# Last head of a two-layer attention kernel: last output weights in the other raw buffer, last context in two query halves, last weighing by three engines

### What does this kernel compute?

```python
xn = layernorm(x)
first = attention(xn)                                  # 16 heads of 8, rotary
xv = einsum('bsd,hedp->bshep', xn, v_w)
v = einsum('bshep,bshe->bhsp', xv, gate_v)             # top-2 gates, dense
att = softmax(q k^T * SCALE)
ctx = einsum('bhqk,bhkp->bqhp', att, v)
out = einsum('bshep,hepd->bsd', ctx[:, :, :, None, :] * gate_o[..., None], o_w)
x + first + out
```

### What does the change do?

The output weights of the last head are loaded into `raw_v`, which no more value weights need, and ScalarE rounds them after the maxima of the last head (`T`) instead of between the weighings of its value tiles 3 and 4. In the last step the output products of head 6 go ahead of the whole context of head 7, and that context is made in two halves of 128 queries, one in the usual bank and one in a score bank, each rounded by ScalarE and split by VectorE by itself. The last output products go by query tile and not by expert half. Of tile 0 VectorE weighs experts 0 to 3 and ScalarE 4 to 7; of tile 1 VectorE 0 to 5 and ScalarE 6 and 7, whose products have a bank of their own. GpSimd adds ScalarE's part, VectorE its own two running sums and, last, GpSimd's. New semaphores are left out below.

```diff
     if s == n:
-        return [*scores, post[0], post[1], products[0], post[2], *products[1:]]
+        return [*scores, *post, ("R", n, 0), ("R", n, 1)]
     v01, a0, m0, v23, a1, a2, m1, v45, a3, turn, v67, a4, v67b, a5 = second_layer_order(s + 1)
...
             a3, post[2], turn, products[1], v67, a4, products[2], v67b, a5, products[3]]
+
+
+FAR = [E2 // 2, E2 - 2]
...
             count(item)
+    for key in ("context", "far"):
+        st[key] = len(st)
     return d, st
...
     prod = sb(mid, "prod", [P, ACT_TILES, E2 // 2, P])
+    own_sum = prod[:, 1, 0:NQ, :]
+    far_sum = prod[:, 1, NQ:2 * NQ, :]
     part2, part1 = sb(mid, "part2", [P, BATCH, 2, P]), sb(mid, "part1", [P, BATCH, P])
...
     tokens_at = [psum[:, 6 * HALF:7 * HALF], pv]
+
+    def last_context(t):
+        return st_at(ST_AT["context"])[:, 0:P] if t else pv[:, 0:P]
...
         sp.wait_ge(prob_used, BEATS)
-        for h in range(H2):
+        for h in range(H2 - 1):
             wait(sp, wo_split, h)
...
                 sp.dma_start(raw_v[:, :], wv[h + 3]).then_inc(rv_loaded, 16)
+
+        sp.wait_ge(wv_split, H2)
+        sp.dma_start(raw_v[:, :], wo[H2 - 1]).then_inc(last_loaded, 16)
...
             pool.wait_ge(wo_hi_made, h + 1)
-            pool.tensor_tensor(wo_lo[h % 2][:, :], raw_o[:, :], wo_hi[h % 2][:, :], ALU.subtract).then_inc(wo_split, 1)
+            raw = raw_o if h + 1 < H2 else raw_v
+            pool.tensor_tensor(wo_lo[h % 2][:, :], raw[:, :], wo_hi[h % 2][:, :], ALU.subtract).then_inc(wo_split, 1)
...
                 add_parts(s + 1, 1)
+        pool.wait_ge(far_weighed, 1)
+        link(pool.tensor_tensor(prod[:, 0, 0:2, :], prod[:, 0, 0:2, :], prod[:, 0, 2:4, :], ALU.add))
+        pool.tensor_tensor(far_sum[:, 0, :], prod[:, 0, 0, :], prod[:, 0, 1, :], ALU.add).then_inc(far_summed, 1)
+        pool.wait_ge(far_weighed, 2)
+        pool.tensor_tensor(far_sum[:, 1, :], prod[:, 2, 0, :], prod[:, 2, 1, :], ALU.add).then_inc(far_summed, 1)
...
         def round_o(h):
-            act.wait_ge(ro_loaded, 16 * (h + 1))
+            if h + 1 < H2:
+                act.wait_ge(ro_loaded, 16 * (h + 1))
+            else:
+                act.wait_ge(last_loaded, 16)
             if h >= 2:
                 act.wait_ge(d_filled, D_AT["O", h - 2, 1] + 1)
-            act.activation(wo_hi[h % 2][:, :], raw_o[:, :], ACT.Copy).then_inc(wo_hi_made, 1)
+            raw = raw_o if h + 1 < H2 else raw_v
+            act.activation(wo_hi[h % 2][:, :], raw[:, :], ACT.Copy).then_inc(wo_hi_made, 1)
...
                     round_o(s)
-                if item == ("A", H2 - 1, ACT_TILES - 2):
-                    round_o(H2 - 1)
-                if item == ("R", s, NT // 2 - 1):
+                if item == ("R", s, NT // 2 - 1) and s + 1 < H2:
                     move_context(s)
                 beside([item])
+                if item == ("T", H2 - 1):
+                    round_o(H2 - 1)
+        for t in range(NQ):
+            act.wait_ge(half_turned, t + 1)
+            act.wait_ge(ctx_split, H2 - 1)
+            rows = slice(t * P, (t + 1) * P)
+            act.activation(ctx_hi[:, rows], last_context(t), ACT.Copy).then_inc(ctx_hi_made, 1)
+        act.wait_ge(d_freed, D_AT["N", H2 - 1] + 1)
+        for t in range(NQ):
+            n = D_AT["O", H2 - 1, t]
+            if t == 0:
+                act.wait_ge(d_filled, n + 1)
+                bank = d_at(n)[:, HALF:WIDE]
+            else:
+                act.wait_ge(st_filled, ST_AT["far"] + 1)
+                bank = st_at(ST_AT["far"])
+            for i, e in enumerate(range(FAR[t], E2)):
+                ins = act.activation(prod[:, 2 * t, i, :], bank[:, i * P:(i + 1) * P], ACT.Copy, scale=go[:, t, e:e + 1])
+            ins.then_inc(far_weighed, 1)
...
             return d_at(n)
-
-        def product_low_last(bank, l_hi, l_lo, r_hi, r_lo):
-
-            pe.matmul(bank, l_hi, r_hi, start=True, stop=False)
-            pe.matmul(bank, l_hi, r_lo, start=False, stop=False)
-            pe.wait_ge(ctx_split, H2)
-            return pe.matmul(bank, l_lo, r_hi, start=False, stop=True)
...
+        def context_half(t):
+
+            if t == 0:
+                pe.wait_ge(ctx_split, H2 - 1)
+                pe.wait_ge(v_summed, 2 * H2)
+                pe.wait_ge(d_freed, D_AT["V", H2 - 1, NT - 2, 1] + 1)
+                pe.wait_ge(st_freed, ST_AT["S", H2 - 1, NT // 2 - 1] + 1)
+            out = last_context(t)
+            if t:
+                fill("context")
+            for key in range(NT):
+                at = key % (NT // 2) * QS + t * P
+                ins = pe.matmul(out, v_f[(H2 - 1) % 2][:, key, :], prob[:, (2 * (H2 - 1) + key // (NT // 2)) % PROBS, at:at + P],
+                                start=key == 0, stop=key == NT - 1)
+            ins.then_inc(half_turned, 1)
+            if t:
+                pe.wait_ge(half_turned, 2)
+                pe.sem_inc(st_filled, 1)
+
         def context(s, k):
+            if s == H2 - 1:
+                return context_half(k)
             if k == 0:
...
         def outputs(h, half):
-            last = h == H2 - 1
+            if h == H2 - 1:
+                return last_outputs(half)
             if half == 0:
-                if last:
-                    pe.wait_ge(ctx_hi_made, h + 1)
-                else:
-                    pe.wait_ge(ctx_split, h + 1)
+                pe.wait_ge(ctx_split, h + 1)
                 pe.wait_ge(wo_split, h + 1)
...
                 rows = slice(t * P, (t + 1) * P)
-                ins = (product_low_last if last else product)(
-                    bank[:, t * HALF:(t + 1) * HALF], ctx_hi[:, rows], ctx_lo[:, rows], wo_hi[h % 2][:, cols],
-                    wo_lo[h % 2][:, cols])
+                ins = product(bank[:, t * HALF:(t + 1) * HALF], ctx_hi[:, rows], ctx_lo[:, rows], wo_hi[h % 2][:, cols],
+                              wo_lo[h % 2][:, cols])
             ins.then_inc(d_filled, 1)
+
+        def last_outputs(t):
+
+            h = H2 - 1
+            pe.wait_ge(ctx_split, h + t + 1)
+            if t == 0:
+                pe.wait_ge(wo_split, h + 1)
+            rows = slice(t * P, (t + 1) * P)
+            bank = room(D_AT["O", h, t])
+            mid = FAR[t] * P
+            for cols in (slice(0, HALF), slice(HALF, WIDE if t == 0 else mid)):
+                ins = product(bank[:, cols], ctx_hi[:, rows], ctx_lo[:, rows], wo_hi[h % 2][:, cols], wo_lo[h % 2][:, cols])
+                ins.then_inc(d_filled if cols.start else out_half, 1)
+            if t:
+                cols = slice(mid, WIDE)
+                product(fill("far")[:, 0:WIDE - mid], ctx_hi[:, rows], ctx_lo[:, rows], wo_hi[h % 2][:, cols],
+                        wo_lo[h % 2][:, cols]).then_inc(st_filled, 1)
...
+        def split_last(t):
+
+            rows = slice(t * P, (t + 1) * P)
+            dve.wait_ge(ctx_hi_made, H2 + t)
+            dve.tensor_tensor(ctx_lo[:, rows], last_context(t), ctx_hi[:, rows], ALU.subtract).then_inc(ctx_split, 1)
+
         def split_context(s):
...
+        def last_outputs(t):
+
+            n = D_AT["O", H2 - 1, t]
+            outs = [acc[:, t, :], own_sum[:, t, :]]
+            dve.wait_ge(out_half, t + 1)
+            for e in range(FAR[t]):
+                if e == E2 // 2:
+                    dve.wait_ge(d_filled, n + 1)
+                if e:
+                    settle(but=1)
+                src = d_at(n)[:, e * P:(e + 1) * P]
+                g = go[:, t, e:e + 1]
+                if e == 1:
+                    ins = dve.tensor_scalar(outs[1], src, g, None, ALU.mult)
+                else:
+                    ins = dve.scalar_tensor_tensor(out=outs[e % 2], in0=src, scalar=g, in1=outs[e % 2], op0=ALU.mult, op1=ALU.add)
+                mark(ins)
+            settle()
+            ins = dve.tensor_tensor(outs[0], outs[0], outs[1], ALU.add)
+            if t == 0:
+                ins.then_inc(d_freed, 1)
+            else:
+                then(ins)
+                dve.wait_ge(d_freed, D_AT["O", H2 - 1, 0] + 1)
+                dve.wait_ge(far_summed, 2)
+                dve.tensor_tensor(acc[:, :, :], acc[:, :, :], far_sum[:, :, :], ALU.add).then_inc(d_freed, 1)
+
         def outputs(h, half):
+            if h == H2 - 1:
+                return last_outputs(half)
             before = D_AT["O", h, 0] if half else D_AT["O", h - 1, 1] if h else D_AT["D",]
...
             beside(first)
-            if s:
+            if s == H2:
+                split_last(0)
+                split_last(1)
+            elif s:
                 split_context(s - 1)
```

### What does the profiler show before the change?

The page is one execution under the profiler, slowest core; times in us unless marked ns, Lnnn a source line. Parts: engine busy times, 40 slices in busy tenths (PEclk is TensorE's granted clock), DMA queues, the critical chain, the costliest instruction groups (busy, mean ns, idle before and its releaser), DMA issues.

```text
span 276.6 us, 4551 instructions; the slowest of 8 cores (275.0 to 276.6 us)
## 1 busy us (share of the span) xinstructions
PE 262.3 (95%) x1530; PEld 208.3 (75%) x1530; DVE 216.1 (78%) x623; ACT 156.3 (57%) x385; POOL 162.8 (59%) x115
## 2 busy tenths in 40 slices
PE   8988899898998999999999999999999999999982
PEld 8877676565675667878888788888888888888771
DVE  5798999699583636768987887987987888788476
ACT  2464897968769665736635634643653653461700
POOL 2462900413501750798597597597687868559870
PEclk9999999999999999999999999999999999999999
DMA  4800000020000201310211202202012002002000
GB/s 123 224 27 0 0 2 1 0 78 0 2 0 2 76 1 44 111 56 23 77 23 55 77 1 76 62 17 76 19 60 76 0 4 76 1 0 78 0 0 19
DMA packets 3480, 10.84 MB, mean 39 GB/s; under 512 B 385, under 2 KB 898, under 8 KB 3330
## 3 DMA queue, kind: packets, MB, share of 16 engines
q1 hardware_dynamic: 3312, 10.49, 12.4%
q10 hardware_dynamic: 146, 0.07, 0.1%
HBM read 10.43 MB, written 0.13 MB: 38 GB/s over the span
## 4 chain that ended last, share of the span: by engine, by line
PE 74%; DVE 10%; ACT 5%; POOL 4%; issue 4%; DMA 1%; POOLq 0%; DVEq 0%; ACTq 0%
PE psum L814 15%; PE psum L816 14%; PE psum L815 14%; PE psum L919 7%; PE psum L992 5%; PE psum L975 5%; DVE max_pad L1183 5%; PE psum L831 4%; PE psum L692 3%; PE psum L880 2%; POOL p_sum L419 2%; ACT prod L588 2%; ACT q_t L575 1%; DVE acc L1208 1%; DMA raw_o<-in_wo 1%
## 5 line engine op out<-in xcount | busy, mean ns | idle before, releaser
L588 ACT ACTIVATE prod<-psum,gates 128x128 f32<-128x128 f32 x192 | 54.6, 371 | 47.8 <-PE psum L816 47.8
L1208 DVE SCALAR_TENSOR_TENSOR v_f<-psum,gates,v_f 128x128 f32<-128x128 f32 x256 | 69.6, 342 | 6.0 <-PE psum L816 6.0
L814 PE MATMUL psum<-wv_hi,x_hi 128*128 128x512 f32 x128 | 56.8, 444 | 0.9 <-ACT q_t L575 0.9
L816 PE MATMUL psum<-wv_lo,x_hi 128*128 128x512 f32 x128 | 50.5, 395 | 0.0
L815 PE MATMUL psum<-wv_hi,x_lo 128*128 128x512 f32 x128 | 50.3, 393 | 0.0
L1183 DVE TENSOR_REDUCE max_pad<-psum 128x1 f32<-128x1024 f32 x32 | 38.2, 1217 | 7.3 <-PE psum L831 7.2
L633 ACT ACTIVATE prob<-psum 128x512 f32<-128x512 f32 x64 | 34.5, 604 | 10.9 <-PE psum L992 10.7
L1206 DVE TENSOR_SCALAR v_f<-psum,gates 128x128 f32<-128x128 f32 x64 | 19.5, 347 | 26.3 <-PE psum L816 26.2
L1208 DVE SCALAR_TENSOR_TENSOR acc<-psum,go,acc 128x128 f32<-128x128 f32 x128 | 34.5, 343 | 1.9 <-PE psum L816 0.7
L402 POOL TENSOR_TENSOR part<-prod 128x768 f32<-128x768 f32 x16 | 29.4, 1840 | 10.5 <-ACT prod L588 10.5
L372 POOL TENSOR_TENSOR wv_lo<-raw_v,wv_hi 128x1024 fp32r<-128x1024 f32 x8 | 19.1, 2394 | 24.6 <-ACT wv_hi L555 15.6
(11 more groups left out here) (157 smaller groups left out, 474.0 us busy)
## 6 DMA issues: line engine op xcount, KB each, us to landing
raw_v<-in_wv SPq DMA_DIRECT2D x8, 512.0 KB, 4.0
raw_o<-in_wo SPq DMA_DIRECT2D x8, 512.0 KB, 3.9
wqk_s<-in_wqk SPq DMA_DIRECT2D x1, 1024.0 KB, 7.6
x_all<-in_x SPq DMA_DIRECT2D x2, 256.0 KB, 3.5
w_in_s<-in_w_in SPq DMA_DIRECT2D x1, 256.0 KB, 5.0
out<-acc SPq DMA_DIRECT2D x1, 128.0 KB, 1.7
rest_s<-in_rest_in SPq DMA_DIRECT2D x1, 69.0 KB, 1.9
turns_s<-in_turns ACTq DMA_DIRECT2D x1, 64.0 KB, 4.8
```

The source lines that it names most:

```text
L588: ins = act.activation(prod[:, t, e, :], bank[:, e * P:(e + 1) * P], ACT.Copy, scale=gates[:, col:col + 1])
L814: pe.matmul(bank, l_hi, r_hi, start=True, stop=False)
L816: return pe.matmul(bank, l_hi, r_lo, start=False, stop=True)
L1208: ins = dve.scalar_tensor_tensor(out=outs[side], in0=src, scalar=g, in1=outs[side], op0=ALU.mult, op1=ALU.add)
```

### How fast was the old version?

| What | us |
|---|---|
| median of 3 runs | 278.63 (278.4 to 278.64) |
| profiled execution, device time | 278.37 |
| its span, slowest core | 276.6 |
| busy TensorE matmul / weight load | 262.3 / 208.3 |
| busy VectorE | 216.1 |
| busy ScalarE | 156.3 |
| busy GpSimd | 162.8 |

### What happened to the run time?

Faster: a run takes 0.63% less time than it did.

The changed kernel takes 276.81 us (median of 4 runs, 276.44 to 277.01) where the kernel before took 278.54 us beside it; the ratio is 0.9937, 95% interval 0.9919 to 0.9954, so 1.7 us less. The profiled execution took 276.89 us, its slowest core 275.1 us.

A forecast was written before the change was run, and what follows sets the result against it. The prediction took a chain through the last head, from late output weights through GpSimd to the last transposes, not TensorE, to bound the kernel's end. Gains of 1.1, 0.55 and 0.4 less 0.15 made 1.9 us: 276.7 us, range 276.0 to 277.5.

The forecast's parts named there:

- The chain through ScalarE's wait, GpSimd's low part and the denominators: In the last head, late output weights delay GpSimd's low part by 1.13 us, and TensorE's last transposes wait for its denominators.
- The gain from that wait: First term: with early weights GpSimd starts the last low part without a gap; transposes move about 1.1 us forward, to 267.0.
- the predicted sum of 1.9: Whole gain at the kernel's end: 1.1 + 0.55 + 0.4 - 0.15 = 1.9 us less.
- VectorE starts about 0.55 us sooner by query tiles: Second term, last output products: VectorE may weigh after the first half of one tile, so about 0.55 us goes.
- Ten weighings and three adds take 3.9 us: Third term, VectorE's tail: ten weighings (2.7 us) and three adds at 0.4 each replace 4.36 us, a gain of 0.4.
- a late join costs 0.15: In the tail, 0.15 us kept in case the part from ScalarE and GpSimd is ready late for VectorE's join.
- The context in narrow passes takes about 4 us and ends just before the transposes: TensorE's last step: 32 passes near 4 us, from about 262.6 to 266.6, just before the transposes.
- The rival, half-width passes as slow as full-width ones: Last context: at 0.23 us per pass it takes 7.3 us, weighing starts near 271.5, about 279.5 us; slower given 0.04.

### Why was the prediction right, and where its terms were off?

The forecast was 276.7 us (276.0 to 277.5), faster; measured were 276.81 us against 278.54.

The main cause is two separate savings in the last head: a wait that is gone, and a shorter tail. First, GpSimd no longer waits for the last block of output weights: with the early load alone, and everything else as before, the kernel took 277.79 us against 278.8. The stretch from the low part of head 6 (the start of GpSimd's subtraction on the output weights of the head before) to TensorE's last transposes (those of the softmax denominators) fell from a mean of 18.19 us to 17.48. Second, the tail from those transposes to the out transfer fell from 6.36 to 5.46 us: with all but the early load, the kernel took 277.63 us against 278.8, with that tail of 5.46. Of these 0.90 us, 0.81 come from the weighings that went to ScalarE: with all of them left to VectorE the tail was 6.27. The context in halves has no part in the gain: in one piece it gave 276.85 us and the same two stretches. The new order of TensorE's last step does not move the transposes, as the old order with the early load had a first stretch of 17.48 too; the shorter tail was not run with the old order.

- *The chain through ScalarE's wait, GpSimd's low part and the denominators sets the last transposes, and loading the weights early breaks it.* Right, and by the load alone: the rounding, told as moved forward, stands at the same place of ScalarE's list as before, behind the maxima of the last head and ahead of its last two weighings. After the change GpSimd ran without the 1.13 us gap, and the transposes were still released by its last denominator add.
- *The gain from that wait was put at 1.1 us, read from one core, the slowest.* Near for the time, too large for the mean core. The kernel with the early load alone gained 1.01 us in its median, and the core that was read went from a stretch of 18.49 us to 17.45. But the gap before GpSimd's low part was 0.50 us on one core and 1.24 on another, and the mean over eight cores gained 0.72. Why the whole gain was 1.7 us and not the predicted sum of 1.9 stays open: the medians of the kernel before in its two series, 278.54 and 278.8, differ by more than that, and beside the second the kernel with the context in one piece, whose two stretches are those of the whole change, gained 1.95.
- *VectorE starts about 0.55 us sooner by query tiles.* Right, 0.61: it began 1.36 us after the transposes (268.86 against 267.50, on the slowest core) and before it began 1.97 after them (270.09 against 268.12). The old start was told as waiting for four products of 512 columns; the trace has six matmuls ahead of it, two products of three each, and the first half of a tile is one product. But with the weighing left to VectorE alone, still by query tiles, the tail was 6.27 us, only 0.09 less than before: two joins came with it.
- *Ten weighings and three adds take 3.9 us, and a late join costs 0.15.* The sum of both, 4.05, was measured as 4.07, which is luck, as errors in three parts cancel. The ten weighings took 2.59 us and not 2.7. The adds cost 1.48 us with their waits, where 1.2 was estimated: first join 0.33 (269.90, when the next weighing would have come at the 0.26 spacing, to 270.23), second 0.72 (271.78 to 272.50), last 0.43. No join was late: GpSimd's last add ended at 272.32 us, and VectorE's own second join at 272.47. Instead that join itself took 0.57 us while GpSimd's add ran, and the first took 0.29 while none ran. With no GpSimd add in the tail, both joins took 0.29. An estimate from these ends: at 0.29 the second join would have ended at 272.19, and the last add would then have waited for GpSimd until 272.32, so the slow join cost about 0.15 us.
- *The context in narrow passes takes about 4 us and ends just before the transposes.* Right: 3.81 us, from 262.96 to 266.77, transposes at 267.50.
- *The rival, half-width passes as slow as full-width ones, 279.5 us.* It did not come: 32 passes of 128 columns took 3.81 us, and 16 of 256 columns 3.69.

### What carries over to other kernels?

When an engine's list runs without a gap behind one wait, the whole wait comes back at the end as soon as its cause is moved, here by using a buffer that had fallen idle: the mean gap fell from 0.83 to 0.08 us, and the stretch behind it by 0.72. Read its size on all cores, as a transfer's end differs between them: the same 512 KB took 3.2 to 3.9 us from issue to landing on the eight cores before. Moving a call in the program text is not moving the work: look where it stands in its engine's list. Cutting a tail so that it starts sooner pays little by itself if it needs partial sums that must be joined: here the earlier start gained 0.61 us and its joins left 0.09, and only moving six of sixteen weighings to another engine made it worth 0.90. Whether one sum per tile, without joins, would do better was not run. Splitting work that is already done before the releasing wait ends bought nothing: 276.81 us with the context in halves, 276.85 in one piece.

### What did the runs show of the hardware?

The slow join was not foreseen. VectorE's 128x128 add of two SBUF operands took 0.57 us (0.56 on one core) beside a GpSimd add and 0.29 us without one, on all eight cores after the change. With the adds of GpSimd and the weighings of ScalarE taken out of the tail, both joins took 0.29 on all eight cores. ScalarE is not the reason: its last weighing (start 270.79, 0.62 us) had ended before the join began at 271.90. GpSimd in the tail, after:

```profile
270.66 0.72 POOL L457 TENSOR_TENSOR prod<-prod 128x256 f32<-128x256 f32 x1 [3.22 <-ACT prod L718]
271.46 0.45 POOL L458 TENSOR_TENSOR prod<-prod 128x128 f32<-128x128 f32 x1
271.87 0.45 POOL L460 TENSOR_TENSOR prod<-prod 128x128 f32<-128x128 f32 x1
```

The add from 271.87 to 272.32 us lies beside the VectorE join of 271.90; GpSimd's equal add of 271.46 lies beside weighings, with one operand in PSUM and one in SBUF, and takes 0.45 too, while the weighings keep their spacing of 0.26. So here VectorE's instruction paid, and GpSimd's span did not grow. The Trainium skill, "GPSIMD Engine Reference", section "1. Specifications", says that GpSimd shares its SBUF interfaces with VectorE, with contention for VectorE instructions that read two SBUF inputs; this case agrees, 0.57 against 0.29 us for the add of two SBUF operands, and no change for the weighings.

A pass of fp32 matmul with half the columns took about half the time: 3.81 us for 32 passes of 128 columns (3.73 in the kernel with the weights loaded as before) and 3.69 for 16 of 256, so twice as many weight loads added 0.12 us at most.
